# A fused attention and expert kernel: batch 1's q and k are saved unrotated by ScalarE and finished in the first attention turn

**Profiler page.** One profiled execution on the slowest core, in us unless ns is written; L12 is line 12 of the kernel. 1 busy time (PEld: TensorE's weight loads), 2 busy tenths in 40 slices (PEclk: granted clock), 3 DMA queues, 4 the chain that ended last, 5 costly groups with the idle time before them and its releaser, 6 DMA issues. The chain is left out here.

```text
span 308.4 us, 6072 instructions
## 1 busy us (share of the span) xinstructions
PE 264.7 (86%) x2176; PEld 155.3 (50%) x2176; DVE 130.7 (42%) x389; ACT 200.3 (65%) x257; POOL 160.9 (52%) x279
## 2 busy tenths in 40 slices
PE   4999258897979799999989879999989999999960
PEld 2355112332323235333323246667649999999950
DVE  0699600110202024532102028545454457887880
ACT  2011178999999999999999934521283666656610
POOL 5788521625243376546252403057778724777773
PEclk9999758999999999999999999999999999999995
DMA  5499998563939999603000000001176163010000
GB/s 141 157 369 381 300 316 323 153 225 101 285 72 231 52 225 101 139 2 133 6 2 2 0 2 0 0 32 56 51 153 186 53 178 107 21 33 23 26 8 0
DMA packets 37808, 35.82 MB, mean 116 GB/s; under 512 B 11173, under 2 KB 27432, under 8 KB 37779
## 3 DMA queue, kind: packets, MB, share of 16 engines
q1 hardware_dynamic: 36050, 32.38, 40.3%
q0 software_dynamic: 1728, 3.05, 3.0%
HBM read 20.03 MB, written 15.90 MB: 117 GB/s over the span
## 5 line engine op out<-in xcount | busy, mean ns | idle before, releaser
L759 ACT ACTIVATE p_sb<-ps_s 128x1024 f32<-128x1024 f32 x144 | 133.9, 1051 | 9.9 <-PE ps_s L686 9.3
L802 POOL TENSOR_SCALAR_AFFINE_SELECT p_sb<-p_sb 128x256 f32<-128x256 f32 x128 | 49.7, 407 | 78.3 <-ACT p_sb L759 75.8
L662 PE MATMUL ps_pv<-p_sb,v_st 128*32 128x512 f32 (+3 forms) x768 | 78.2, 502 | 0.6 <-POOL p_sb L802 0.5
L686 PE MATMUL ps_s<-qT,kT 32*128 32x512 f32 (+3 forms) x384 | 37.7, 423 | 20.3 <-ACT p_sb L759 16.5
L686 PEld LDWEIGHTS ps_s<-qT,kT 32*128 32x128 f32 x384 | 17.2, 188 | 67.7 <-ACT p_sb L759 53.8
L819 DVE COPY o_sb<-ps_pv 128x512 f32<-128x512 f32 x16 | 11.0, 690 | 67.5 <-PE ps_pv L662 67.5
L662 PEld LDWEIGHTS ps_pv<-p_sb,v_st 128*32 128x32 f32 x768 | 17.8, 109 | 25.6 <-issue 21.1
L1277 ACT ACTIVATE v<-w_ug 128x1024 f32 x22 | 23.3, 1057 | 5.8 <-issue 5.8
L1190 PE MATMUL ps_y<-w_d,ex_hT 128*128 x176 | 24.0, 279 | 1.9 <-DVE ex_y L1442 1.5
L1052 POOL DMA_INDIRECT out<-ex_normal,ex_ids_to x22 | 23.1, 1049 | 4.4 <-issue 4.4
L1232 ACT ACTIVATE ex_gate<-ps_g 128x512 f32<-128x512 f32 x16 | 9.5, 594 | 24.4 <-PE ps_g L1098 24.4
(11 more groups left out here) (163 smaller groups left out, 365.3 us busy)
## 6 DMA issues: line engine op xcount, KB each, us to landing
qT<-q_parts SPq DMA_DIRECT2D x8, 512.0 KB, 4.8
kT<-k_parts SPq DMA_DIRECT2D x8, 512.0 KB, 6.3
q_parts<-parts SPq DMA_DIRECT2D x4, 512.0 KB, 5.3
k_parts<-parts SPq DMA_DIRECT2D x4, 512.0 KB, 6.3
w_ug<-in_L_ffn_Wu SPq DMA_DIRECT2D x1, 1792.0 KB, 10.5
w_ug<-in_L_ffn_Wg SPq DMA_DIRECT2D x1, 1792.0 KB, 10.8
expert_in<-zeros SPq DMA_DIRECT2D x1, 1408.0 KB, 15.9
sums<-zeros SPq DMA_DIRECT2D x1, 1408.0 KB, 16.0
```

Of the source, the lines that this page charges most:

```text
L662: mm = pe.matmul(ps_pv[q % 2][h * VW:(h + 1) * VW, q0:QC], m.v_st[b][:, kt, h, :], p_sb[:, slot, h, at:at + width], start=j in CHUNK_START ...
L686: mm = pe.matmul(ps_s[i % S_BUFS][:, h % 2, at:at + width], m.kT[b][rows, kt * P:(kt + 1) * P], m.qT[b][rows, c * QC + q0:(c + 1) * QC], s ...
L759: act.activation(p_sb[:, (it * GROUPS + j) % P_SLOTS, 2 * pair:2 * pair + 2, :], ps_s[i % S_BUFS][:, :, :], ACT.Exp, scale=SCALE)\
L802: pool.affine_select(out=heads[:, :, a:a + P], in_=heads[:, :, a:a + P], compare_op=ALU.is_ge, fill=0.0, base=0, pattern=[[0, 2], [1, P]], ...
```

**Starting point.**

| | us |
|---|---|
| median of 3 runs | 310.5 (309.58 to 310.62) |
| the profiled execution: time, span | 310.46, 308.4 |
| TensorE busy | 264.7 (86%) |
| ScalarE busy | 200.3 (65%) |
| GpSimd busy | 160.9 (52%) |
| VectorE busy | 130.7 (42%) |
| first and last exponential of `attend` start | 40.7, 176.0 |

**Reference program.**

```python
B, T, C = 2, 1024, 128          # 16 heads of 8 features
qkv = x @ W_qkv + b_qkv         # q, k, v: [B, H, T, 8]
q = _rope_interleaved(q, cos, sin)
k = _rope_interleaved(k, cos, sin)
attn = softmax(q @ k^T / sqrt(8) + causal)
x = layernorm(x + (attn @ v) @ W_proj + b_proj)
# experts: top-1 of 7 routed experts (weight 2 p) and one shared expert, SwiGLU, 128 -> 512 -> 128
x = layernorm(x + 2 * p * routed(x) + shared(x))
```

**Change tried.**

`project` still makes all features, but only batch 0's q and k are rotated, split and stored there. Batch 1's are copied with their bias from PSUM to SBUF by ScalarE (`save`), and the bound on the scores takes the magnitudes of those unrotated copies; it compares per head the product of the two sums of squares. In the first attention turn VectorE rotates and splits the four saved pieces (`rotate_saved`), SyncE stores them, and TensorE makes batch 1's v (`late_v`), which VectorE copies. The bias of v is no longer a matmul: GpSimd adds it where it stages v. The copies live where the experts' weights come later, so those loads are moved behind the stores. The functions `store_part` and `rotate_saved` are new; `store_part` holds what the store loop of `project` held.

```diff
-    ITEMS_P = [(n, which) for n in range(CHUNKS) for which in range(2)]
+    ITEMS_P = [(n, which) for n in range(NC_Q) for which in range(2)]
...
+                def store_shift(which, b):
+                    dst = d.parts[which].rearrange("(f s) t -> f s t", s=SLOTS_F)[:, MAX_SLOT, b * T:(b + 1) * T]
+                    src = m.shift_b[:, which, :].unsqueeze(1).to_broadcast([P, NC_Q, QC])
+                    sp.dma_start(dst.rearrange("f (n t) -> f n t", n=NC_Q), src).then_inc(ctx.parts_stored[b], 16)
                 for i, (n, which) in enumerate(ITEMS_P):
                     for part in range(PARTS):
                         sp.wait_ge((high_ready, low_ready)[part], i + 1)
-                        slots = part_slots(which, part)
-                        dst = d.parts[which].rearrange("(f s) t -> f s t", s=SLOTS_F)
-                        dst = dst[:, slots, n * QC:(n + 1) * QC]
-                        src = m.parts[:, i, part, :].unsqueeze(1)
-                        sp.dma_start(dst, src.to_broadcast([P, len(range(*slots.indices(SLOTS_F))), QC]))\
-                            .then_inc(ctx.parts_stored[n // NC_Q], 16)
+                        store_part(sp, d, m, i, part, ctx.parts_stored[0])
                     if i < 2:
                         sp.wait_ge(consts_made, 1)
-                        dst = d.parts[i].rearrange("(f s) t -> f s t", s=SLOTS_F)[:, MAX_SLOT, :]
-                        src = m.shift_b[:, i, :].unsqueeze(1).to_broadcast([P, CHUNKS, QC])
-                        sp.dma_start(dst.rearrange("f (n t) -> f n t", n=CHUNKS), src)\
-                            .then_inc(ctx.parts_stored[0], 16)
-                    if i == 2 * NC_Q:
-                        sp.wait_ge(ctx.parts_stored[0], ctx.PARTS_STORED[0])
-                        stage_heads(sp, d, m, 0, GH, 0, 0, ctx.staged[0])
+                        store_shift(i, 0)
+                sp.wait_ge(ctx.parts_stored[0], ctx.PARTS_STORED[0])
+                stage_heads(sp, d, m, 0, GH, 0, 0, ctx.staged[0])
+                for which in range(2):
+                    store_shift(which, 1)
...
-                    if n >= 2:
-                        pe.wait_ge(v_done, n - 1)
-                    pe.wait_ge(bias_loaded, 4 * 16)
-                    pe.matmul(ps_v[n % 2][:, :, :], m.ones_f[0:1, :],
-                              b_v[:, :].unsqueeze(1).to_broadcast([1, TPC, C]), start=True, stop=False)
                     for t in range(TPC):
-                        mm = pe.matmul(ps_v[n % 2][:, t, :], xT[:, n, t * P:(t + 1) * P],
-                                       m.w_qkv[:, 2 * C:3 * C], start=False, stop=t == TPC - 1)
+                        mm = pe.matmul(ps_v[n][:, t, :], xT[n][:, t * P:(t + 1) * P],
+                                       m.w_qkv[:, 2 * C:3 * C], start=True, stop=True)
                     mm.then_inc(v_ready, 1)
                 transpose_x(0)
...
                 for n in range(CHUNKS):
                     pe.wait_ge(xT_copied, n + 1)
                     for which in range(2):
-                        if n >= 1:
+                        if 1 <= n <= NC_Q:
                             pe.wait_ge(turned, 2 * (n - 1) + which + 1)
+                        if n > NC_Q:
+                            pe.wait_ge(raw_copied, which + 1)
                         pe.matmul(ps_f[which][0][:, :], m.w_qkv[:, which * C:(which + 1) * C],
-                                  xT[:, n, :], start=True, stop=True)
+                                  xT[n], start=True, stop=True)
                         if n == 0:
                             pe.wait_ge(swapped, 2)
                         pe.matmul(ps_f[which][1][:, :], w_swap[:, which * C:(which + 1) * C],
-                                  xT[:, n, :], start=True, stop=True).then_inc(features_ready, 1)
+                                  xT[n], start=True, stop=True).then_inc(features_ready, 1)
                     if n + 1 < CHUNKS:
                         transpose_x(n + 1)
-                    if n >= 1:
+                    if 1 <= n <= NC_Q:
                         make_v(n - 1)
-                make_v(CHUNKS - 1)
                 pe.wait_ge(greatest, 1)
                 pe.wait_ge(consts_made, 2)
-                pe.matmul(ps_x[0][0:1, 0:H], reach[:, 0:1], head_of[:, :], start=True, stop=True)\
-                    .then_inc(bound_ready, 1)
+                for which in range(2):
+                    mm = pe.matmul(ps_x[0][0:1, which * H:(which + 1) * H], reach[:, which:which + 1],
+                                   head_of[:, :], start=True, stop=True)
+                mm.then_inc(bound_ready, 1)
...
+                def copy_v(n):
+                    act.wait_ge(v_ready, n + 1)
+                    act.activation(m.v[:, n * TPC:(n + 1) * TPC, :], ps_v[n][:, :, :], ACT.Copy)\
+                        .then_inc(v_done, 1)
+                def save(r):
+                    act.wait_ge(features_ready, SAVED + r + 1)
+                    for half in range(2):
+                        mm = act.activation(m.raw[:, r, half, :], ps_f[r % 2][half][:, :], ACT.Identity,
+                                            bias=b_col[:, half, r % 2:r % 2 + 1])
+                    mm.then_inc(raw_copied, 1)
                 copy_x(0)
                 copy_x(1)
-                for j in range(len(ITEMS_P) + 1):
-                    if j in (2, 4):
-                        copy_x(1 + j // 2)
-                    if j % 2 == 1 and j >= 3 or j == len(ITEMS_P):
-                        n = (j + 1) // 2 - 2 if j < len(ITEMS_P) else CHUNKS - 1
-                        act.wait_ge(v_ready, n + 1)
-                        act.activation(m.v[:, n * TPC:(n + 1) * TPC, :], ps_v[n % 2][:, :, :], ACT.Copy)\
-                            .then_inc(v_done, 1)
+                copy_x(2)
+                copy_v(0)
+                act.wait_ge(bias_loaded, 4 * 16)
+                save(0)
+                save(1)
+                copy_x(3)
+                copy_v(1)
+                save(2)
+                save(3)
...
-                    dve.wait_ge(bounded, len(ITEMS_P))
+                    dve.wait_ge(bounded, 2 * CHUNKS)
                     dve.reduce_max(top2[:, :], most[:, :, :], AX.X).then_inc(dve_step, 1)
                     dve.wait_ge(dve_step, step())
-                    dve.tensor_tensor(reach[:, :], top2[:, 0:1], top2[:, 1:2], ALU.mult).then_inc(greatest, 1)
+                    dve.tensor_tensor(reach[:, :], top2[:, :], top2[:, :], ALU.mult).then_inc(greatest, 1)
                     dve.wait_ge(bound_ready, 1)
-                    dve.reduce_max(bound[:, :], ps_x[0][0:1, 0:H], AX.X).then_inc(dve_step, 1)
+                    dve.tensor_copy(beyond[:, :], ps_x[0][0:1, 0:H]).then_inc(dve_step, 1)
                     dve.wait_ge(dve_step, step())
-                    dve.tensor_scalar(m.unsafe[:, :], bound[:, :], SAFE_SCORE / SCALE, None, ALU.is_gt)\
+                    dve.tensor_tensor(product[:, :], beyond[:, :], ps_x[0][0:1, H:2 * H], ALU.mult)\
                         .then_inc(dve_step, 1)
+                    dve.wait_ge(dve_step, step())
+                    dve.tensor_scalar(beyond[:, :], product[:, :], (SAFE_SCORE / SCALE) ** 2, 1.0, ALU.is_le,
+                                      ALU.is_lt).then_inc(dve_step, 1)
+                    dve.wait_ge(dve_step, step())
+                    dve.reduce_max(m.unsafe[:, :], beyond[:, :], AX.X).then_inc(dve_step, 1)
...
+                for r in range(2 * NC_Q):
+                    dve.wait_ge(raw_copied, r + 1)
+                    dve.tensor_reduce(most[:, r % 2, NC_Q + r // 2:NC_Q + r // 2 + 1], m.raw[:, r, 0, :], AX.X,
+                                      ALU.max, apply_absolute_value=True).then_inc(bounded, 1)
+                bound_scores()
...
+def rotate_saved(dve, m, r, made, step, count):
+    if r:
+        dve.wait_ge(made, 2 * r)
+    i, at = SAVED + r, r // 2 * QC
+    dve.tensor_tensor(m.late_turn[:, :, :], m.raw[:, r, :, :], m.rope[:, :, at:at + QC], ALU.mult).then_inc(step, 1)
+    dve.wait_ge(step, count())
+    dve.tensor_tensor(m.late_rot[:, :], m.late_turn[:, 0, :], m.late_turn[:, 1, :], ALU.add).then_inc(step, 1)
+    dve.wait_ge(step, count())
+    dve.tensor_scalar(m.parts[:, i, 0, :].bitcast(I32), m.late_rot[:, :].bitcast(I32), HIGH_BITS, None,
+                      ALU.bitwise_and).then_inc(made, 1)
+    dve.wait_ge(made, 2 * r + 1)
+    dve.tensor_tensor(m.parts[:, i, 1, :], m.late_rot[:, :], m.parts[:, i, 0, :], ALU.subtract).then_inc(made, 1)
...
+    LATE_V = (3, 5)
...
                 load_small()
+                for r in range(2 * NC_Q):
+                    for part in range(PARTS):
+                        sp.wait_ge(late_made, r * PARTS + part + 1)
+                        store_part(sp, d, m, SAVED + r, part, ctx.parts_stored[1])
+                restage(1, 0)
+                load_down()
+                load_shared()
                 load_routed(0)
-                restage(1, 0)
```

(99 more changed lines are left out.)

**After the run.**

| | before | after |
|---|---|---|
| median, us | 310.56 (309.58 to 311.23, 4 runs) | 307.07 (306.4 to 307.89, 4 runs) |
| span of the profiled execution | 308.4 | 305.2 |
| first exponential starts | 40.67 | 34.84 |
| last exponential ends | 177.16 | 173.27 |

A forecast was written before the change was run, and what follows sets the result against it. The prediction took VectorE's chain to the flag to hold the start of attention. From 310.5 us it took 6.0 gained there and added 2.0 given back in turn 0: 306.5 us, range 304.3 to 309.2.

The forecast's parts named there:

- 6.0 us gained at the start of attention: Start of attention: four of eight VectorE items removed, so scores start at about 33.8 us instead of 39.78; gain 6.0 us.
- The chain to the flag: End of first stage: last features at 26.7 us, ScalarE's two copies to 28.1, last reduction and bound to about 30.4.
- From the flag to the scores: Between the stages: the same 3.4 us as before for leaving and entering blocks, so scores start at about 33.8 us.
- Staging "should land by then": Staging load before attention: issued about 28 us with fewer stores ahead, it should land by the scores' start at about 33.8.
- The give-back of 2.0 us: Turn 0: late v's eight matmuls on TensorE, 2.3 us, more at the low clock, delay exponentials by some 2 us.
- Rotations of 3.7 us each, off the path: VectorE in turn 0: four rotations of about 3.7 us and two copies take 16 us, off the path if before first output.
- The other side of the forecast: Turn 0: rotations slowed beside GpSimd's masks, TensorE waits for v's first copy, 7 us idle exponentials, 311.5 us; chance slower 0.07.

**Why the prediction was right, and which of its steps were off.**

The forecast was 306.5 us: 6.0 us gained at the start of attention, 2.0 given back in its first turn. Measured were 307.07 us, 3.5 us below the 310.56 of the kernel before.

**The main cause.** VectorE no longer rotates and splits batch 1's q and k ahead of the flag that all engines wait for at the end of the first stage. The flag is ready at 30.34 us instead of 36.37, and the first scores start at 33.94 instead of 39.78, 5.84 us earlier. VectorE's end was not the only one: SyncE's last store issue had ended at 37.11, behind the flag. Its stores of batch 1 wait for the rotated data and moved along with them, so that SyncE's last issue now ends at 29.27. With the four rotations put back on VectorE there, and nothing else, the flag came at 39.65, the scores at 41.81, and the kernel took 314.42 us. With only the stores moved out of the first stage and VectorE's work left, the scores started 1.25 us earlier and the kernel took 311.87 us against 310.63: no gain that the times show.

**The chain to the flag: right within 0.15 us.** Last features at 26.7 (measured 26.83), ScalarE's last copy at 28.1 (28.14), flag at about 30.4 (30.34).

**From the flag to the scores: right in sum, by luck, and wrong in what it was made of.** The 3.4 us were read as a fixed price of leaving and entering blocks, with VectorE as the one that ends last. In the kernel before SyncE's last store issue ended later than the flag, at 37.11, since its last two stores took 2.62 us to issue; with the staging load moved ahead of batch 1's stores it ended at 39.25, the flag came at 36.12, and scores started at 41.97. And the price is no constant: 2.16 us between flag and scores in the two kernels whose DMA engines were idle there (stores alone moved, and rotations put back), 3.41 in the kernel before. In the changed kernel the engines were in the next stage after 3.0 to 3.1 us, and then TensorE waited half a microsecond for the load of kT. Together 3.6.

**Staging "should land by then": missed by that half microsecond.** It was issued at 27.43, not 28, but kT was the last to be ready. With the batch 1 reductions left out, which put the flag 1.8 us ahead, the scores still waited for the load of kT and the kernel took 307.38 us, no less: a shorter chain to the flag buys nothing more.

**The give-back of 2.0 us: right in size (1.94 in the profile), in part by luck, and mostly in its cause.** The forecast put all of it down to batch 1's v, made late by TensorE. With that v made in the first stage again, 1.45 us of it went away; the other half microsecond was not forecast. The price is mostly one of clock. Before the scores TensorE had been idle and its granted clock was at the lower of its two levels, 1.2 GHz; there a group's scores and products take 0.80 + 1.94 us, more than the 1.96 us of its two exponentials, so whatever is added stalls ScalarE. The first half of late v took 2.07 us there (1.57 us of idle exponentials, of which 0.55 stood there without it too), the second 1.16 us at 2.4 GHz (0.43 us). Together TensorE spent 3.23 us on it, where the forecast had 2.3 "more at the low clock". Moved two groups back, where the clock had risen, both cost 0.43 us or less, and the kernel took 305.8 us. The rest of the give-back, about half a microsecond, needs neither late v nor rotations: with the stores moved alone, and neither of them in turn 0, idle time was 1.30 us against 0.77, and the clock rose 9.1 us after the first exponential and not 7.3. In the changed kernel it rose after 8.6. The profiles line up by this delay. Without late v in turn 0, idle time was 0.66 to 0.77 us where the clock rose after 7.3 to 7.7 us, and 1.21 to 1.30 where it rose after 8.7 to 9.1; with late v at the same two groups it was 1.89, 2.66 and 2.89 us for 6.9, 8.6 and 9.1. Why the clock rises when it does is open. These are the windows of the kernel before and of the kernel after in which it rises (the third column from the end is the clock, as a share of 2.4 GHz):

```profile
47.67:48.67 1.00, 1.00 (x12) 0.12 (x4) 0.00 (x0) 1.00 (x2) 0.16 (x1) 0.83 1.01 382
```

```profile
42.84:43.84 1.00, 1.00 (x11) 0.36 (x9) 0.51 (x1) 0.48 (x1) 0.00 (x0) 0.70 0.76 293
```

The Trainium skill, "TensorE: Matmul & The Clock Gate", Part 1, says that one and the same kernel shows different numbers of matmuls at the low clock from run to run. Each kernel has one profile here, so no run shows it for one kernel; over the eight kernels, whose first three groups are alike, the rise came between 6.9 and 9.1 us after the first exponential.

**Rotations of 3.7 us each, off the path: right as far as shown.** They took 3.1 to 3.8 us, and VectorE was done at 51.42 us, 1.8 us before the first output wanted it. The other side of the forecast, TensorE held in order by VectorE's first copy of v, did not come: the copy of v ended at 44.0, and TensorE needed it at 46.4. One thing is open: with the rotations back in the first stage turn 0 lost 0.77 us less, as its clock rose 1.7 us earlier, and whether the late rotations have a part in when it rises no run shows.

**What is left** is 0.6 us between 306.5 and 307.07. In the two profiles the last stage was 0.7 us longer after; its length varies by 1.8 us over kernels whose last stage is the same code (by 0.7 over those in which the clock did not fall there), so this is not settled.

**What to carry to other kernels.**

Take work out of the chain to a point where all engines meet, and look at once for the end that stood next to it: here SyncE's issues 0.7 us behind the flag, and then a load half a microsecond behind the engines. Work moved off that chain should go to where the engine has slack at the clock it will have there; right behind a pause TensorE has none: there half of the matmuls cost 1.0 us of idle exponentials, two groups later 0.43. Copying raw data with a spare engine and finishing it where the other is idle is worth the extra passes.

**What the runs showed of the hardware.**

**An operation's price depends on who else works.** The pass that takes the high bits, the same form each time, took 1.08 us in the first stage, beside GpSimd's additions and subtractions, and 0.43 us in turn 0; with the rotations back in the first stage, where GpSimd had nothing left to do, it took 0.43 us there too. Two lines of the changed kernel by form (total busy, mean ns of one):

```profile
L422 DVE TENSOR_SCALAR parts<-rot 128x512 int32<-128x512 int32 x4 | 4.3, 1077 | 0.0
L450 DVE TENSOR_SCALAR parts<-w_ug 128x512 int32<-128x512 int32 x4 | 1.7, 427 | 0.1
```

The Trainium skill, "GPSIMD Engine Reference", section 1 (Specifications), says that GpSimd shares its SBUF interfaces with VectorE and contends with VectorE instructions in a two-port mode or with two SBUF inputs. The trace agrees: so it was with the tiny product of the bound too, 1.25 us beside a GpSimd subtraction in the kernel before and 0.16 us in the changed one, where GpSimd was done. With the batch 1 reductions left out this same product ran earlier, beside a GpSimd subtraction again, and took 1.26 us. The kernel before, then the changed one:

```profile
34.47 1.25 DVE L374 TENSOR_TENSOR reach<-top 128x1 f32<-128x1 f32 x1
```

```profile
29.09 0.16 DVE L388 TENSOR_TENSOR reach<-top 128x2 f32<-128x2 f32 x1
```

**Entering a stage took longer under DMA traffic.** From the flag to SyncE's next issue it took 1.97 us in both kernels without traffic, 2.95 in the changed kernel at a DMA share of 0.94 and 3.21 in the kernel before at 1.05. Part of the last may be SyncE's own late end: 2.47 us lie between that end and the entry. What in the entry is slowed, and whether the traffic is the cause, is open; the trace shows no packets of the instruction queues in that stretch, and it wasn't tried.

**A store's issue has no fixed price.** Two stores took SyncE 1.7 us to issue in the first stage of the changed kernel, but 2.62 us at the end of that stage in the kernel before and 2.55 us with staging ahead of the stores. The DMA share was 1.03 (at 20.91 to 22.61 us), 0.89 and 1.06 in these stretches, so the share alone doesn't explain it; why is open.

**TensorE's clock can fall without a cause that the trace shows.** With batch 1's v back in the first stage, the profile shows TensorE at the lower clock for three microseconds at the start of the last stage, where the changed kernel ran the same matmuls at 2.4 GHz; that stage took 132.98 us against 131.93. What TensorE did in the five microseconds ahead of it was the same in both. The window of that kernel, and then of the changed kernel at the same point:

```profile
178.82:179.82 1.00, 1.00 (x4) 0.48 (x3) 0.00 (x0) 0.66 (x2) 0.00 (x0) 0.50 0.00 0
```

```profile
179.27:180.27 1.00, 1.00 (x4) 0.45 (x3) 0.00 (x0) 0.79 (x2) 0.00 (x0) 1.00 0.06 16
```

The kernel with its stores moved alone shows the same fall, and its last stage took 133.1 us. The other six profiles have no such fall, and 131.2 to 131.9 us. How often it comes is not known: each kernel was profiled once, and the runs of the kernel before spread by 3.9 us too. A difference of 1.1 to 1.8 us can thus stem from the clock alone, and the time from the first to the last exponential told more than a median.
